# The gates of a GRU layer as three fp32r products, with the steps of the middle layers placed anew

**Trace summary.** The page is one execution under the profiler, slowest core; times in us unless marked ns, Lnnn a source line. Parts: engine busy times, 40 slices in busy tenths (PEclk is TensorE's granted clock), DMA queues, the critical chain, the costliest instruction groups (busy, mean ns, idle before and its releaser), DMA issues.

```text
span 1359.8 us, 15719 instructions
## 1 busy us (share of the span) xinstructions
PE 1309.5 (96%) x5494; PEld 969.0 (71%) x5494; DVE 1112.4 (82%) x1509; ACT 861.1 (63%) x1286; POOL 151.5 (11%) x178
## 2 busy tenths in 40 slices
PE   7999999999899999999999999998999999999997
PEld 4566888888678876777877778776777777556664
DVE  6898888998999788766655898779999999845665
ACT  5446766446666677765555678655566656468885
POOL 0001110000000000000000100000000000177775
PEclk9999999999999999999999999999999999999999
DMA  9789998657776685666555889900111111499996
GB/s 355 242 318 344 363 338 303 200 185 272 285 245 232 218 326 173 206 208 216 175 195 182 288 290 332 353 27 2 52 40 54 55 47 47 165 363 374 386 385 228
DMA packets 87470, 308.28 MB, mean 227 GB/s; under 512 B 11360, under 2 KB 11488, under 8 KB 87392
## 3 DMA queue, kind: packets, MB, share of 16 engines
q1 hardware_dynamic: 78048, 280.01, 58.6%
q0 software_dynamic: 9344, 27.27, 5.7%
HBM read 303.04 MB, written 4.19 MB: 226 GB/s over the span
## 4 chain that ended last, share of the span: by engine, by line
PE 66%; DVE 30%; ACT 3%; issue 2%; DMA 0%; ACTq 0%; DVEq 0%
PE ps L490 14%; PE ps L492 14%; PE ps L491 14%; PE ps L495 12%; DVE best_at L1258 9%; DVE rows_T L1254 9%; DVE A_lo L1170 5%; PE ps L565 1%; PE ps L593 1%; PE ps L594 1%; PE ps L528 1%; DVE hn L1016 1%; DVE stats L1001 1%; PE ps L534 1%; PE ps L552 1%
## 5 line engine op out<-in xcount | busy, mean ns | idle before, releaser
L709 ACT ACTIVATE A_hi<-ring 128x1024 fp32r<-128x1024 f32 x399 | 412.6, 1055 | 113.1 <-PE ps L492 89.6
L1170 DVE TENSOR_TENSOR A_lo<-ring,A_hi 128x1024 fp32r<-128x1024 f32 x354 | 420.2, 1218 | 68.6 <-ACT A_hi L709 66.1
L490 PE MATMUL ps<-A_hi,G_odd_hi 128*128 128x512 f32 x602 | 256.5, 426 | 2.2 <-DVE A_lo L1170 2.2
L492 PE MATMUL ps<-A_hi,G_odd_lo 128*128 128x512 f32 x602 | 236.4, 393 | 0.0
L491 PE MATMUL ps<-A_lo,G_odd_hi 128*128 128x512 f32 x602 | 235.7, 392 | 0.0
L490 PE MATMUL ps<-A_hi,G_even_hi 128*128 128x512 f32 x428 | 178.8, 418 | 0.2 <-DVE A_lo L1170 0.2
L709 ACT ACTIVATE scores<-ps,neg_sq 128x1024 f32<-128x1024 f32 x128 | 137.3, 1111 | 53.6 <-PE ps L670 29.5
L492 PE MATMUL ps<-A_hi,G_even_lo 128*128 128x512 f32 x428 | 167.1, 390 | 0.0
L491 PE MATMUL ps<-A_lo,G_even_hi 128*128 128x512 f32 x428 | 166.7, 390 | 0.0
L495 PE MATMUL ps<-ring,G_last 128*128 128x512 f32 x332 | 152.5, 592 | 0.0
L1254 DVE MAX8 rows_T<-scores 128x8 f32<-128x4096 f32 x32 | 141.3, 4415 | 7.4 <-ACT scores L709 7.4
(11 more groups left out here) (144 smaller groups left out, 1562.8 us busy)
## 6 DMA issues: line engine op xcount, KB each, us to landing
ring<-adj_t SPq DMA_DIRECT2D x524, 512.0 KB, 5.0
row_piece<-adj_rows POOLq DMA_DIRECT2D x32, 512.0 KB, 6.6
X<-x_rows SPq DMA_DIRECT2D x8, 256.0 KB, 7.2
scaled_rows<-G_last POOLq DMA_DIRECT2D x8, 256.0 KB, 2.7
landing<-scaled_rows,best_at POOLq DMA_INDIRECT x128, 5.4
out_rows<-X SPq DMA_DIRECT2D x8, 256.0 KB, 5.6
pack<-packed SPq DMA_DIRECT2D x1, 836.0 KB, 14.6
pack<-packed SPq DMA_DIRECT2D x1, 192.0 KB, 3.9
```

The lines of the kernel that those rows point to most:

```text
L490: mm(acc, G_hi[odd][:, kb, t, :], hi, start=start, stop=False)
L492: done = mm(acc, G_lo[odd][:, kb, t, :], hi, start=False, stop=stop)
L709: return nc.scalar.activation(out_ap, in_ap, func, **k)
L1170: v_.tensor_tensor(A_lo[:, s, :, :], ring[:, s, :, :], hi, ALU.subtract).then_inc(lower_ready, 1)
```

**Old kernel.**

| | before |
|---|---|
| time, median of 3 runs | 1362.16 us (1361.3 to 1362.56) |
| the profiled execution, its time and its span | 1361.59 us, 1359.8 us |
| TensorE matmul busy | 1309.5 us (96%) |
| VectorE busy | 1112.4 us (82%) |
| ScalarE busy | 861.1 us (63%) |
| chain that ended last | TensorE 66%, VectorE 30%, ScalarE 3%, issue 2% |
| mean granted TensorE clock | 0.994 |

**Reference program.**

```python
def gru_cell(x, h, W_ih, W_hh, b_ih, b_hh):
    gi = x @ W_ih.T + b_ih
    gh = h @ W_hh.T + b_hh
    i_r, i_z, i_n = jnp.split(gi, 3, axis=-1)
    h_r, h_z, h_n = jnp.split(gh, 3, axis=-1)
    r = jax.nn.sigmoid(i_r + h_r)
    z = jax.nn.sigmoid(i_z + h_z)
    n = jnp.tanh(i_n + r * h_n)
    return (1.0 - z) * n + z * h

h = jnp.maximum(_layernorm(x), 0.0); x = x + L0(h, adj)   # sums, two products, relu
h = jnp.maximum(_layernorm(x), 0.0); x = x + L1(h, adj)   # degree scaling, row norm
h = jnp.maximum(_layernorm(x), 0.0)
msg = relu((adj @ h) @ W_msg.T + b_msg)
x = x + gru_cell(msg, h, W_ih, W_hh, b_ih, b_hh)          # L2
h = jnp.maximum(_layernorm(x), 0.0); x = x + L3(h, adj)   # four nearest rows, then a last product with adj
```

**Change tried.** Each gate product becomes three fp32r products, of an upper and a lower part of the weights and of the activations. The parts of the weights are made once, behind visit 168; those of state and message in every block (h_upper, h_lower, msg_upper, msg_lower). The new tiles lie over parts of others whose use doesn't overlap with theirs. The planner's table is set anew for layers 1, 2 and 3 (counted from 0), and for VectorE's lead, STAGGER[2] and OWN_US[2]; layer 0 keeps its entries.

```diff
-LEAD = {"PE": 0, "ACT": 4, "DVE": 3}
+LEAD = {"PE": 0, "ACT": 4, "DVE": 2}
...
-    1: (("DVE", "add_out", 0.3), ("ACT", "move_out", 0.3), ("PE", "natural", 1.8), ("DVE", "l1_rows", 3.5),
-        ("ACT", "squares", 6.0), ("DVE", "square_floor", 7.5), ("ACT", "norms", 8.0), ("DVE", "residual", 9.5),
-        ("ACT", "roots", 12.5), ("DVE", "normalise", 12.5), ("PE", "h_transposes", 15.3), ("ACT", "rectify", 17.3),
-        ("PE", "operand", 18.0), ("ACT", "operand_out", 19.3), ("DVE", "operand_rest", 19.8)),
-    2: (("DVE", "add_out", 0.3), ("ACT", "move_out", 4.5), ("PE", "gates_rz", 5.8), ("ACT", "sigmoids", 9.5),
-        ("PE", "gates_n", 10.0), ("DVE", "reset", 12.5), ("ACT", "candidate", 15.5), ("DVE", "update", 15.5),
-        ("PE", "natural", 21.2), ("DVE", "residual", 23.8), ("ACT", "roots", 26.0), ("DVE", "normalise", 26.0),
-        ("PE", "h_transposes", 28.8), ("ACT", "rectify", 28.8), ("PE", "operand", 31.0),
-        ("ACT", "operand_out", 33.5), ("DVE", "operand_rest", 35.0)),
-    3: (("DVE", "add_out", 0.3), ("ACT", "move_out", 0.3), ("PE", "natural", 1.8), ("DVE", "lap_rows", 3.0),
-        ("PE", "z_transposes", 5.5), ("ACT", "z_out", 6.5), ("ACT", "squares", 7.0), ("DVE", "z_rest", 7.2),
-        ("DVE", "square_parts", 9.0), ("PE", "square_row", 11.0), ("ACT", "aug_out", 12.0)),
+    1: (("DVE", "add_out", 2.3), ("ACT", "move_out", 2.3), ("PE", "natural", 3.8), ("DVE", "l1_rows", 5.5),
+        ("ACT", "squares", 8.0), ("DVE", "square_floor", 9.0), ("ACT", "norms", 10.5), ("DVE", "residual", 12.0),
+        ("ACT", "roots", 14.5), ("DVE", "normalise", 14.5), ("PE", "h_transposes", 17.3), ("ACT", "rectify", 19.3),
+        ("PE", "operand", 20.0), ("ACT", "operand_out", 23.3), ("DVE", "operand_rest", 23.3)),
+    2: (("DVE", "add_out", 2.1), ("ACT", "h_upper", 2.1), ("DVE", "h_lower", 5.0), ("ACT", "move_out", 6.5),
+        ("ACT", "msg_upper", 6.6), ("DVE", "msg_lower", 6.6), ("PE", "gates_rz", 9.0), ("ACT", "sigmoids", 11.2),
+        ("PE", "gates_n", 12.2), ("DVE", "reset", 15.0), ("ACT", "candidate", 17.5), ("DVE", "update", 18.0),
+        ("PE", "natural", 23.2), ("DVE", "residual", 23.8), ("ACT", "roots", 27.0), ("DVE", "normalise", 27.5),
+        ("PE", "h_transposes", 29.8), ("ACT", "rectify", 32.3), ("PE", "operand", 33.8),
+        ("ACT", "operand_out", 35.0), ("DVE", "operand_rest", 35.0)),
+    3: (("DVE", "add_out", 0.3), ("ACT", "move_out", 0.3), ("PE", "natural", 3.8), ("DVE", "lap_rows", 6.5),
+        ("PE", "z_transposes", 8.5), ("ACT", "z_out", 9.0), ("ACT", "squares", 11.0), ("DVE", "z_rest", 12.0),
+        ("DVE", "square_parts", 13.0), ("PE", "square_row", 16.0), ("ACT", "aug_out", 20.5)),
...
-STAGGER = {0: 11.0, 1: 16.0, 2: 14.0, 3: 9.0}
-OWN_US = {0: 2.2, 1: 1.9, 2: 7.9, 3: 1.8}
+STAGGER = {0: 11.0, 1: 16.0, 2: 16.0, 3: 9.0}
+OWN_US = {0: 2.2, 1: 1.9, 2: 6.8, 3: 1.8}
...
+GATES_AT = NB * UNITS + 40
...
+            def gate(bank, i, hi, lo, start, stop):
+                g = (i - W_IR) * P
+                mm(ps[:, bank, :], gate_hi[:, g:g + P], hi[:, :], start=start, stop=False)
+                mm(ps[:, bank, :], gate_hi[:, g:g + P], lo[:, :], start=False, stop=False)
+                return mm(ps[:, bank, :], gate_lo[:, g:g + P], hi[:, :], start=False, stop=stop)
+
             def gates_rz(b):
-                pe.wait_ge(moved, PLAN.moved["move_out", 2, b])
+                pe.wait_ge(wlo_ready, 1)
+                pe.wait_ge(hlo_ready, nth_in(2, b))
+                pe.wait_ge(mlo_ready, nth_in(2, b))
...
-                    mm(ps[:, AUX + n, :], w(wi), sums_of(2, b), start=True, stop=False)
-                    last = mm(ps[:, AUX + n, :], w(wh), in_a[:, b, :], start=False, stop=True)
+                    gate(AUX + n, wi, msg_hi, msg_lo, True, False)
+                    last = gate(AUX + n, wh, h_hi, h_lo, False, True)
...
             def gates_n(b):
                 pe.wait_ge(rz_ready, nth_in(2, b))
-                mm(ps[:, AUX, :], w(W_IN), sums_of(2, b), start=True, stop=True)
-                mm(ps[:, AUX + 1, :], w(W_HN), in_a[:, b, :], start=True, stop=True).then_inc(n_full, 1)
+                gate(AUX, W_IN, msg_hi, msg_lo, True, True)
+                gate(AUX + 1, W_HN, h_hi, h_lo, True, True).then_inc(n_full, 1)
...
+            def gate_weights():
+                act.wait_ge(nat_full, NB)
+                act.wait_ge(rest_loaded, 16)
+                f(gate_hi[:, :], gate_w, ACT.Copy).then_inc(whi_ready, 1)
+
+            def h_upper(b):
+                act.wait_ge(hTs_ready, nth_h(1, b))
+                if rank[2, b]:
+                    act.wait_ge(n_full, rank[2, b])
+                else:
+                    act.wait_ge(row_summed, len(pieces))
+                f(h_hi[:, :], in_a[:, b, :], ACT.Copy).then_inc(hhi_ready, 1)
+
+            def msg_upper(b):
+                act.wait_ge(moved, PLAN.moved["move_out", 2, b])
+                if rank[2, b]:
+                    act.wait_ge(n_full, rank[2, b])
+                f(msg_hi[:, :], sums_of(2, b), ACT.Copy).then_inc(mhi_ready, 1)
...
+            def gate_rests():
+                dve.wait_ge(whi_ready, 1)
+                v_.tensor_tensor(gate_lo[:, :], gate_w, gate_hi[:, :].bitcast(fp32), ALU.subtract).then_inc(wlo_ready, 1)
+
+            def h_lower(b):
+                dve.wait_ge(hhi_ready, nth_in(2, b))
+                v_.tensor_tensor(h_lo[:, :], in_a[:, b, :], h_hi[:, :].bitcast(fp32), ALU.subtract).then_inc(hlo_ready, 1)
+
+            def msg_lower(b):
+                dve.wait_ge(mhi_ready, nth_in(2, b))
+                v_.tensor_tensor(msg_lo[:, :], sums_of(2, b), msg_hi[:, :].bitcast(fp32),
+                                 ALU.subtract).then_inc(mlo_ready, 1)
```

More of the change, by code:

```diff
@@ L270, in gnn_stack @@
         a_at, b_at, hi_at = take("area_a", 16), take("area_b", 16), take("area_hi", 4 * STAGED)
-        sums_at = take("area_sums", 16)
+        sums_at, rows_at, pack_at = take("area_sums", 16), take("area_rows", 4), take("area_pack", 9)
         G_hi = [at("G_even_hi", [P, NB, TPB, P], r32, even), at("G_odd_hi", [P, NB, TPB, P], r32, odd_at)]
@@ L295, in gnn_stack @@
         A_hi = at("A_hi", [P, STAGED, UK, BLK], r32, hi_at)
-        pack = sb("pack", [P, PACK])
+        pack = at("pack", [P, PACK], fp32, pack_at)
         colsum = at("colsum", [P, TPB, BLK], fp32, sums_at)
@@ L301, in gnn_stack @@
         gate_r, new, gate_z, cand = (colsum[:, i, :] for i in range(4))
-        rows_T = sb("rows_T", [P, 2, BLK])
+        rows_T = at("rows_T", [P, 2, BLK], fp32, rows_at)
         nat = sb("nat", [P, TPB, P])
@@ L305, in gnn_stack @@
         hn = sb("hn", [P, TPB, P])
+        msg_hi, msg_lo, h_hi, h_lo = (at(name, [P, BLK], r32, sums_at + 8192 + 2048 * i)
+                                      for i, name in enumerate(("msg_hi", "msg_lo", "h_hi", "h_lo")))
+        gate_w = pack[:, W_IR * P:(W_HN + 1) * P]
+        gate_hi = at("gate_hi", [P, 6 * P], r32, rows_at)
+        gate_lo = at("gate_lo", [P, 6 * P], r32, pack_at + 4 * P * W_IR)
         hTs = sb("hTs", [P, BLK])
@@ L361, in gnn_stack @@
         v_ready, ss_ready, ssmax_ready, norm_ready = sem("v_ready"), sem("ss_ready"), sem("ssmax_ready"), sem("norm_ready")
+        whi_ready, wlo_ready = sem("whi_ready"), sem("wlo_ready")
+        hhi_ready, hlo_ready, mhi_ready, mlo_ready = (
+            sem("hhi_ready"), sem("hlo_ready"), sem("mhi_ready"), sem("mlo_ready"))
         rz_full, rz_ready, n_full, t_ready, n_ready, u_ready = (
@@ L865, in step @@
                     norms(b)
+                elif name == "h_upper":
+                    h_upper(b)
+                elif name == "msg_upper":
+                    msg_upper(b)
                 elif name == "sigmoids":
@@ L911, in _ @@
                     add_piece(*PLAN.row_sums[v.n])
+                if v.n == GATES_AT:
+                    gate_weights()
                 for name, p, b in PLAN.due["ACT"].get(v.n, ()):
@@ L1187, in step @@
                     square_floor(b)
+                elif name == "h_lower":
+                    h_lower(b)
+                elif name == "msg_lower":
+                    msg_lower(b)
                 elif name == "reset":
@@ L1245, in _ @@
                     fold(v.b)
+                if v.n == GATES_AT:
+                    gate_rests()
                 for name, p, b in PLAN.due["DVE"].get(v.n, ()):
```

**Outcome.** New time over old: 0.9972, so close to no change.

The changed kernel takes 1357.88 us (median of 7 runs, 1357.34 to 1359.74) where the kernel before takes 1362.16 us. The ratio is 0.9972, with a 95% interval of 0.9962 to 0.9981: 4.3 us are gained, and 10 were forecast. The profiled execution has a span of 1355.8 us; of the kernel before it was 1359.8.

The account below looks back on a forecast made before the run. TensorE was taken to bound the stretch with most gates, the chain between steps the first three blocks. Terms of -10.2, +2 and -2 us summed to -10 us: 1352 us, between 1343 and 1361.

Parts of the forecast that it names:

- The forecast had 2, 10.2 and 2: Whole kernel: 2 us won by later placement, 10.2 us by cheaper products in eight blocks, 2 us given back in three blocks.
- the stretch of the later blocks: Where most gates stand: TensorE busy 34.00 of 34.00 us, so its saving counts and copies hide, costing nothing in five blocks.
- The price of a block: Gates of one row block: six fp32 products take 5.4 us, eighteen fp32r ones 4.1, so 1.3 us less.
- I let half of the saving of those three blocks go, about 2 us: First three blocks, where the chain between steps sets the pace: half the saving is lost, about 2 us.
- 10.2 us for eight: Gates of all eight row blocks: 1.3 us less TensorE work per block, 10.2 us in total.
- The split of the weights: The six weight matrices are split once into upper and lower parts; the sum held no cost for it.
- The placement, put at 2 us of gain: Middle layers' steps move by 1 to 4 us; of 5.6 us TensorE idles awaiting inputs, later placement may win 2.
- The same stretch: First three blocks and around ends of second and third layers: VectorE busy 33.61 us of 34.00, TensorE 28.40.
- The way to a slower kernel: At layer changes filling visits run out before the later chain; with serial copies, ends near 1366 us; slower: chance 0.08.

**Why the prediction was wrong in its size.**

(A visit is the work on one 512 KB unit of adj; the order of the visits is the same in all kernels, so the same stretch can be timed in each.)

The main cause of the measured outcome: the copies that split each block's state and message take back most of what the faster products win, nearly all of it in the opening of the third layer. With the copies left out (the gates then multiply weight data in place of state and message) and all else as in the change, the kernel takes 1352.65 us instead of 1357.88. So they cost 5.2 us in medians, 4.5 when each kernel is taken against the runs of before on its own chip; about 2 were allowed for. The ledger, by these gains: the new placement with the old fp32 gates wins 2.8 us, the eighteen products without copies another 6.0, and the copies take 4.5 back, which leaves 4.3. The forecast had 2, 10.2 and 2.

Point by point:

- That TensorE bounds the stretch of the later blocks was right. It stays busy for 34.00 of 34.00 us in 646 to 680 us after the change, and the copies hide there: without them the same four blocks are 0.4 us faster (144.3 against 144.7 us).
- The price of a block, 5.4 us for six fp32 products and 4.1 for eighteen fp32r ones, 1.3 gained, was nearly right where TensorE sets the pace: eighteen took 4.2, and the four later blocks gained 1.25 each, 5.0 together. About 1.0 of the 1.25 is the products' own, measured with the old placement and no copies; the rest came with the placement. The Trainium skill, "FP8 and Floating Point Precision", TensorE Precision Notes, has true fp32 as four passes of the array; here one took 0.86 us against 0.227 for an fp32r product, 3.8 times as long, which agrees.
- The step that failed is "I let half of the saving of those three blocks go, about 2 us". The opening holds four blocks, not three, and the copies cost 4.5 to 5.2 us: visits 224 to 260 took 97.9 us after the change and 97.4 before, where four blocks at 1.25 less 2 would have given 94.4. Without copies they took 92.0 (of the 5.4 us between 97.4 and that, 1.8 are the placement's, which takes 95.6 alone).
- "10.2 us for eight" blocks was too high as well, even with no copies: the eighteen products won 6.0 us. By the stretches, against the same placement with the old gates, they won 4.5 in the four later blocks and 3.6 in the opening, where the kernel also hangs on other engines, and lost 0.9 to the split of the weights; that sum is 1.2 us over the 6.0, and the profiled execution without copies was 1.6 us faster than the median.
- Where the copies cost: with and without them, 0.7 us at the first block's gates, 5.1 at the second's (1.9 of it comes back at the next step), nothing at the third's and 2.0 at the fourth's. At the second block they stand in the in-order queues of VectorE and ScalarE among the steps of the block before. ScalarE began the copy of the state at 515.2 us, behind the first block's candidate, for which it had waited 2.65 us; VectorE finished the last subtraction just before 520 us. The copies' tiles are single, so they also have to wait for the gates of the block before, but these had ended at 512.1 us: here that wasn't what held them. The gates waited 2.5 us for the last copy, after a wait of 2.0 us that the kernel without copies has too (the kernel before doesn't). TensorE had 0.81 us of work in 5.3; from 518.4 us its granted clock was 0.50, the 1.2 GHz level, for 6.8 us, in which twelve products ran 0.43 us apart and not 0.23: 2.4 us more by themselves. The prediction had no term for the clock.
- Wait and load both cost. With the copies made but the gates waiting for none of them the kernel takes 1354.54 us: 1.9 us more than without copies, which is the load on the two engines, and 3.3 less than the changed kernel (2.6 by the gains), which is the waits. The opening has it the other way, 3.4 for the load and 2.5 for the waits, so which is larger stays open. Each part has time at the low clock in it, and what that alone is worth wasn't measured apart.
- The split of the weights, priced at nothing, costs 0.7 us in the old placement and 0.9 in the new: it stands behind visit 168, in a stretch where VectorE has hardly any idle time (33.58 of 34 us, 374 to 408 us), and visits 164 to 172 took 14.2 us with it and 13.3 with the same placement and the old gates.
- The placement, put at 2 us of gain, gained 2.8 alone, but not where it was expected, so its size was in part luck. The gain was to come from 340 to 374 us, in the second layer's opening, where TensorE idled 5.6 us; there it still idles 5.0, and visits 128 to 164 took 66.4 us in both placements. It came in the third layer, 1.8 us in the opening and 0.9 in the later blocks. Over the whole span the waits for hn fell from 10.2 to 1.4 us in the changed kernel, while waits for A_lo rose from 2.3 to 9.6.
- The same stretch was read for the third layer's opening, with VectorE busy for 33.61 us and TensorE for 28.40. The third layer's own, 510 to 544 us before, had 28.50 and 32.16: as a mean VectorE wasn't full there. What held the gates was one spot, 514.66 to 519.96 us in the changed kernel, with VectorE busy for 5.23 of 5.30 us and the copies late in its order.
- The way to a slower kernel named the copies in series at a layer's change, and priced them at 1.3 us twice over three blocks, 7.8 us, more than they cost; the other half of it, a later placed chain that outlasts the filling visits, didn't come, as the placement alone gained. A slower kernel did come with the gates and copies in the old placement, the four new steps put in by a guess of mine: 1373.05 us, 11.6 slower than before, with gates that waited 13.5 us for msg_lo in all. As far as that guess goes, it is the new placement that makes room for the copies.

**What to carry to other kernels.**

An engine's saved time counts only where that engine sets the pace: split the instances of a changed step into those in the steady stretch and those at a stage's opening, and price the latter by the longest chain through all queues, not by the mean of busy time. A conversion that makes a product cheaper is itself a step in front of it; where several blocks follow closely, look for what stands ahead of it in each in-order queue (of the copies' cost here most fell on one block of eight, and the four later blocks hid theirs almost wholly). Where waits of TensorE come close together, the low clock can add to them: 2.4 us here, behind waits of 2.0 and 2.5.

**What the runs showed of the hardware.**

In the changed kernel TensorE stood idle for 2.0 us, ran four transposes, and stood idle for another 1.0 us before the granted clock fell to 0.50 at 518.4 us; it stayed there until 525.3 us, for 5.3 us after the work was back. In the kernel without copies TensorE stood idle for the same 2.0 us, the gates followed the transposes at once, and the clock was at 1.00 from 513 to 525 us. At the full clock, fp32r products of 512 columns with new weights each time started 0.227 us apart; the Trainium skill, "TensorE: Matmul & The Clock Gate", Part 1, measures 215.7 ns for back-to-back matmuls of that width at 2.4 GHz, 5% less, and 426.7 ns at 1.2 GHz, where the trace has 0.43 us.
